# Last layer of a graph network on one core: differences by matmul for ScalarE, waits per eight steps, and register loads behind each product

## The chip, the cores and the metric

The kernel runs on one core of one Trainium2 chip. The metric is the device time of the whole program in microseconds (us), as the median of several runs; lower is better.

## The reference, cut to what matters

Four graph layers run one after another over 100,000 nodes of 32 features and 50,000 edges whose destinations are sorted. The change touches the last layer, and a little of the plan for it that is made two stages earlier. The last layer is a graph convolution with self loops:

```python
dst = jnp.minimum((100000 * uniform(key, (50000,)) ** 2.0).astype(jnp.int32), 99999)   # then sorted
...
deg = jnp.maximum(segment_sum(ones, dst_all), 1.0)[:, None]
inv_sqrt_deg = jax.lax.rsqrt(deg)
h = jnp.einsum('ni,oi->no', feature * inv_sqrt_deg, W)
agg = jax.ops.segment_sum(h[src_all], dst_all, num_segments=n)
out = jax.nn.relu(agg * inv_sqrt_deg + bias)
...
x = x + out
```

So each node gets the sum of `h` over the edges that end in it and over itself. The destinations are 100,000 times the square of a uniform number, so low nodes have many edges and high nodes few. That sets how edge tiles and node tiles interleave below.

## The kernel before, in words

Edges and nodes are padded and cut into NC = 49 chunks. A chunk has 8 edge tiles (392 in all) of 128 edges, and 16 node tiles (784 in all) of 128 nodes. Because the edges are sorted by destination, the pairs of an edge tile and a node tile that touch each other form one path: k.STEPS = 392 + 784 - 1 = 1175 **steps**, each advancing either the edge tile or the node tile by one. A step is one product on TensorE (PE): a 128x128 one-hot matrix (does the run of edges that ends at row p end in node n of this tile?) times 96 columns of terms for the edge tile (3 parts of 32 features). It is an f32 product, and shows in the trace as two MATMUL and two LDWEIGHTS records. It is added in PSUM to the place of the node tile.

Which columns of `terms` and which place in PSUM a step uses is known only at run time. `dve_plan` (L1773 to L1798) works out four lists in an earlier stage (layer2_first): the row (column offset into `terms`), `outs` (offset into PSUM), `chunk` (how many chunks must have arrived) and `unit` (which group of 8 node tiles must have been drained). SyncE stores them to memory (L2015 to L2020); the last layer loads them into SBUF as tiles `rows`, `outs`, `chunk`, `unit` of 16 steps a row. For a product, PE's sequencer must load those numbers from SBUF into registers (TENSOR_LOAD) and form addresses from them (FUSED_REGOPS).

The engines in `layer3` (L2242), each with its own queue:

- **POOL** (GpSimd, L2282) gathers rows of the table by source index into `terms`, 8 indirect DMAs a chunk, 392 in all, and reports each chunk one later (L2278).
- **ACT** (ScalarE) makes the one-hots. Per step it computes the square of (target - column) with `targets` as a per-partition bias (L2301, 128x128, one instruction per step), and per part of 8 steps relu(1 - square) into `hot` (L2309, 128x1024). `hot` has HOTS = 2 blocks of STEP = 16 steps; ACT may refill a block when its products are done (`merged`, counted in blocks of 16).
- **PE** first transposes the step's targets (L2316, 10 times), zeroes the 8 PSUM banks (L2320) and then goes through 74 blocks of 16 steps: two lists of 16 registers (L2238), two single numbers (L2326, L2327), four waits (L2328 to L2331), 16 products (L2334). WINDOW = 32 node tiles (4 units of 8, all 8 banks) are open in PSUM.
- **DVE** (VectorE) copies the transposed targets out of PSUM (L2353), masks the chunks' own terms (L2358), and for each of 98 units of 8 node tiles waits until its last step's block is merged, then reduces, scales, adds the bias, applies relu, selects (L2368 to L2373), clears the place (L2378) and reports it drained.
- **SP** (SyncE) loads lists, own terms and the base of the output, and stores the output (L2405).

The order of the work is that of the program on each queue; nothing is scheduled at run time but by semaphores. The lines around the product:

```python
moving = load_list(pe, f"row{b}", rows[b:b + 1, 0:steps], (NC - 1) * WIDTH + SPAN - F)     # L2324
out = load_list(pe, f"out{b}", outs[b:b + 1, 0:steps], (WINDOW - 1) * P)
arrived = pe.value_load(chunk[b:b + 1, steps - 1:steps], min_val=1, max_val=NC)
free = pe.value_load(unit[b:b + 1, steps - 1:steps], min_val=1, max_val=UNITS)
```

Of the kernel before, what the change touches and what calls it, by code (L numbers as in the profile page):

```python
# [22 lines left out]
P = 128  # L23
# [15 lines left out]
WINDOW = 32  # L39
# [156 lines left out]
def build(nc, d, NC):  # L196
# [4 lines left out]
    with ExitStack() as ctx:  # L201
# [48 lines left out]
        def signal(name, unit=1):  # L250
            return Signal(sem(name), unit)
# [56 lines left out]
        k.hot_half = signal("hot_half")  # L308
        k.merged = signal("merged")
# [25 lines left out]
        k.step_lists = [nc.dram_tensor(f"step_list{n}", (k.PLANS * P,), I32).ap() for n in range(4)]  # L335
# [1417 lines left out]
class StepPlan:  # L1753


    def __init__(self, k, sb):
        self.low, self.count, self.start = sb("low", [P, k.TE]), sb("count", [P, k.TE], F16), sb("start", [P, k.TE])
        self.reached = sb("reached", [P, k.TE])
        self.number = sb("number", [P, k.PLANS])
        self.tiles, self.lasts = sb("tiles", [P, k.PLANS]), sb("lasts", [P, k.PICKS])  # L1760
        self.rows = sb("rows_of_steps", [P, 3, k.PLANS], I32)
        self.outs, self.chunk = sb("outs", [P, k.PLANS], I32), sb("chunk", [P, 2, k.PLANS], I32)
        self.unit, self.steps = sb("unit", [P, k.PLANS], I32), sb("steps", [P, k.PICKS], I32)
# [9 lines left out]
def dve_plan(dve, k, order, plan):  # L1773


    order.settle(dve.tensor_scalar(plan.tiles[:], plan.tiles[:], 1.0, 0.0, ALU.subtract, ALU.max))
    order.note(dve.tensor_copy(k.step_tile[:], plan.tiles[:]))
    order.settle(dve.tensor_copy(plan.rows[:, 0, :], plan.tiles[:]))
    order.settle(dve.tensor_tensor(k.step_node[:], plan.number[:], plan.tiles[:], ALU.subtract))
    order.settle(dve.tensor_copy(plan.unit[:], k.step_node[:]))  # L1780
    order.note(dve.tensor_scalar(plan.outs[:], plan.unit[:], WINDOW - 1, 7, ALU.bitwise_and, ALU.logical_shift_left))
    order.settle(dve.tensor_scalar(plan.unit[:], plan.unit[:], UNIT.bit_length() - 1, None, ALU.arith_shift_right))
    order.note(dve.tensor_scalar(plan.unit[:], plan.unit[:], 1.0, None, ALU.add))
    order.note(dve.tensor_scalar(k.step_node[:], k.step_node[:], float(P), None, ALU.mult))
# [12 lines left out]
    order.settle(dve.tensor_scalar(plan.steps[:], plan.steps[:], STEP.bit_length() - 1, None, ALU.arith_shift_right))  # L1797
    dve.tensor_scalar(plan.steps[:], plan.steps[:], 1.0, None, ALU.add).then_inc(k.planned.sem, 1)  # L1798


def layer2_first(k):
# [3 lines left out]
    with ExitStack() as ctx:  # L1805
# [20 lines left out]
        with nc.Block() as block:  # L1826
# [143 lines left out]
            def _(sp):  # L1970
# [20 lines left out]
                for turn in skewed(NC, LATEST, LEAD):  # L1991
# [23 lines left out]
                    if turn.at == PLANNED + 1:  # L2015
                        sp.wait_ge(*k.planned.at(1))
                        with nc.allow_non_contiguous_dma("a step's number lies on a partition"):
                            for table, data in (*zip(k.step_lists, (plan.rows[:, 0, :], plan.outs[:], plan.chunk[:, 0, :],
                                                                    plan.unit[:])), (k.node_steps, plan.steps[:])):
                                sp.dma_start(table.rearrange("(g p) -> p g", p=P), data).then_inc(k.plan_stored.sem, 16)  # L2020
# [214 lines left out]
def load_list(eng, name, row, top):  # L2235

    registers = [eng.alloc_register(f"{name}_{n}") for n in range(row.shape[1])]
    eng.load(registers, row)  # L2238
    return [bass.RuntimeValue.of_register_unchecked(r).with_bounds(min_val=0, max_val=top) for r in registers]


def layer3(k):  # L2242
# [3 lines left out]
    BASES, UNITS = 3, k.TN // UNIT  # L2246
    WIDTH = PARTS * SPAN
    with ExitStack() as ctx:
# [4 lines left out]
        targets = sb("targets", [P, k.PLANS * P])  # L2253
        rows = sb("rows", [k.BLOCKS, STEP], I32)
        outs = sb("outs", [k.BLOCKS, STEP], I32)
# [17 lines left out]
        with nc.Block() as block:  # L2273
# [16 lines left out]
            def _(act):  # L2290
                act.wait_ge(*k.lists_loaded.at(8))
# [3 lines left out]
                parts = -(-k.STEPS // UNIT)  # L2295
                for part in range(parts + 1):
                    if part < parts:
                        if part >= 2:
                            act.wait_ge(*k.hot_half.at(part - 1))
                        for n in range(part * UNIT, min((part + 1) * UNIT, k.STEPS)):  # L2300
                            last = act.activation(squares[:, n % STEP, :], count[:], ACT.Square, bias=targets[:, n:n + 1], scale=-1.0)  # L2301
                        last.then_inc(k.squared.sem, 1)
                    if part:
                        first, b = (part - 1) * UNIT, (part - 1) * UNIT // STEP
                        at = slice(first % STEP, first % STEP + min(UNIT, k.STEPS - first))
                        if b >= HOTS:
                            act.wait_ge(*k.merged.at(b - HOTS + 1))
                        act.wait_ge(*k.squared.at(part))
# [4 lines left out]
            def _(pe):  # L2313
                pe.wait_ge(*k.lists_loaded.at(8))
                for g in range(k.PLANS):
                    last = pe.transpose(k.banks[:, g * P:(g + 1) * P], shifted[:, g * P:(g + 1) * P], k.ident[:])  # L2316
                last.then_inc(k.turned.sem, 1)
                pe.wait_ge(*k.turned_used.at(1))
                for bank in k.bank:
                    pe.matmul(bank, zeros[:, 0:P], zeros[:], start=True, stop=True)  # L2320
                pe.sem_inc(k.drained.sem, WINDOW // UNIT)
                for b in range(k.BLOCKS):
                    steps = min(STEP, k.STEPS - b * STEP)
                    moving = load_list(pe, f"row{b}", rows[b:b + 1, 0:steps], (NC - 1) * WIDTH + SPAN - F)  # L2324
                    out = load_list(pe, f"out{b}", outs[b:b + 1, 0:steps], (WINDOW - 1) * P)
                    arrived = pe.value_load(chunk[b:b + 1, steps - 1:steps], min_val=1, max_val=NC)  # L2326
                    free = pe.value_load(unit[b:b + 1, steps - 1:steps], min_val=1, max_val=UNITS)  # L2327
# [4 lines left out]
                    for n in range(steps):  # L2332
                        data = terms[:, bass.ds(moving[n], WIDTH)].rearrange("p (t m) -> p t m", t=PARTS)[:, :, 0:F]
                        last = pe.matmul(k.banks[:, bass.ds(out[n], PARTS * F)].rearrange("p (t f) -> p t f", t=PARTS),  # L2334
                                         hot[:, b % HOTS, n, :], data, start=False, stop=True,
                                         skip_group_check=True)
                    last.then_inc(k.merged.sem, 1)

            @block.vector
            def _(dve):  # L2340
# [7 lines left out]
                dve.wait_ge(*k.lists_loaded.at(8))  # L2348
# [12 lines left out]
                for u in range(UNITS):  # L2361
# [4 lines left out]
                    done = dve.value_load(node_steps[u:u + 1, UNIT - 1:UNIT], min_val=1, max_val=k.BLOCKS)  # L2366
# [16 lines left out]
            def _(sp):  # L2383
# [5 lines left out]
                for out, table in zip((rows, outs, chunk, unit), k.step_lists):  # L2389
# [104 lines left out]
```

## Time and profile before

| what | value |
|---|---|
| median of 3 runs | 3510.94 us (3507.84 to 3514.72) |
| profiled execution, its own time | 3516.44 us |
| span of the profiled execution (first to last instruction) | 3514.7 us |
| mean granted TensorE clock | 0.715 |
| busy: PE, PEld, DVE, ACT, POOL | 66%, 50%, 67%, 37%, 70% |
| HBM traffic | 96 GB/s over the span |

PE is TensorE's matmuls, PEld its weight loads (they overlap PE), PEldq PE's sequencer, which executes the register and semaphore instructions and hands products to the engine. Register, branch and semaphore instructions aren't counted as busy. In the rows below "idle before" is the idle time of an engine ahead of a group with what ended it, and "issue" is waiting for nothing that the profile shows. Clock 0.5 is TensorE's lower level, 1.2 GHz; clock 1.0 is 2.4 GHz.

### The profile page before, as it was taken

What the parts mean: (1) busy time and instruction counts of PE and PEld (TensorE: products, weight loads), DVE (VectorE), ACT (ScalarE), POOL (GpSimd) and SP (SyncE); (2) the same over time, 40 slices, a digit from 0 to 9 for tenths busy, and PEclk for the clock granted to TensorE, in tenths of its full rate; (3) what the DMA queues carried; (4) which work ended last, traced back from release to release, by engine and by line L of the source; (5) the groups of instructions that cost most, each with busy time, mean ns of one, the idle gap of its engine ahead of it and who ended that gap; (6) DMA issues with size and microseconds to landing.
All of it is one profiled execution on the core that took longest, in us unless ns stands there. A gap on an engine that the chain in (4) does not pass through costs nothing. (4 is left out here: it accounts for less than half of the span.)

```text
span 3514.7 us, 39423 instructions
## 1 busy us (share of the span) xinstructions
PE 2320.1 (66%) x11274; PEld 1769.4 (50%) x11274; DVE 2351.0 (67%) x5432; ACT 1314.4 (37%) x3317; POOL 2455.5 (70%) x2563
## 2 busy tenths in 40 slices
PE   1895003666657898983667997996666764567776
PEld 0121002444446777762665665664555553567776
DVE  4997864777776667658994442337888873256677
ACT  0000322333322332321222332333333325699997
POOL 5777776777766777753887777776777767777740
PEclk9997555555556877875668998995665555678777
DMA  5101643445542232221233549444444436122221
GB/s 111 27 14 42 170 123 98 130 133 136 136 108 55 68 68 68 64 56 44 82 85 115 153 143 117 150 143 121 117 118 115 119 90 181 35 56 68 68 69 55
DMA packets 276744, 338.38 MB, mean 96 GB/s; under 512 B 66161, under 2 KB 162164, under 8 KB 276508
## 3 DMA queue, kind: packets, MB, share of 16 engines
q1 hardware_dynamic: 200946, 296.09, 27.5%
q0 software_dynamic: 75584, 39.74, 9.7%
q8 instruction: 97, 1.59, 0.2%
q14 instruction: 117, 0.96, 0.1%
HBM read 185.99 MB, written 150.00 MB: 96 GB/s over the span
## 5 line engine op out<-in xcount | busy, mean ns | idle before, releaser
L2334 PE MATMUL banks<-l_terms,l_hot 128*128 x2350 | 393.8, 346 | 197.3 <-POOLq L2278 55.9
L424 POOL DMA_INDIRECT dest_ring<-x,dst_index x392 | 394.9, 1007 | 155.6 <-issue 118.9
L2334 PEld LDWEIGHTS banks<-l_terms,l_hot 128*128 128x128 f32 x2350 | 381.9, 259 | 209.9 <-issue 209.9
L2282 POOL DMA_INDIRECT l_terms<-table,table_index x392 | 371.8, 948 | 136.7 <-issue 108.5
L424 POOL DMA_INDIRECT l2b_ring<-table2b,table_index x392 | 377.3, 962 | 128.1 <-issue 119.2
L424 POOL DMA_INDIRECT l1a_ring<-table,table_index x392 | 372.2, 949 | 135.1 <-issue 119.2
L424 POOL DMA_INDIRECT l2a_ring<-table,table_index x392 | 373.3, 952 | 122.5 <-issue 119.2
L424 POOL DMA_INDIRECT l_ring<-table,src_index x392 | 370.0, 944 | 126.1 <-issue 119.2
L2301 ACT ACTIVATE l_squares<-l_count,l_targets 128x128 bf16<-128x128 f16 x1175 | 359.0, 388 | 8.3 <-DVEq L2354 3.6
L1189 PE MATMUL banks<-ident,l_n_rows 128*128 128x128 f32 x196 | 53.1, 426 | 247.1 <-ACT l_n_rows L1157 247.1
L2368 DVE TENSOR_REDUCE banks<-banks 128x256 f32<-128x512 f32 x98 | 68.1, 695 | 190.6 <-PE banks L2334 190.5
L2309 ACT ACTIVATE l_hot<-l_squares,l_one 128x1024 f32<-128x1024 bf16 x147 | 166.6, 1133 | 67.0 <-PE banks L2334 67.0
L1189 PEld LDWEIGHTS banks<-ident,l_n_rows 128*128 128x128 f32 x196 | 43.6, 259 | 248.3 <-ACT l_n_rows L1157 248.3
L1005 DVE TENSOR_SCALAR dest_hot_lo<-dest_iota_lo,dest_lo 128x784 bf16<-128x784 f16 x392 | 168.1, 429 | 0.0
L469 PE MATMUL banks<-ident,l_rows 128*128 128x128 f32 x98 | 33.5, 445 | 170.0 <-ACT l_rows L1146 170.0
L957 ACT ACTIVATE state<-dest_ring 128x256 f32<-128x256 f32 x49 | 20.0, 413 | 328.0 <-DMA dest_ring<-x,dst_index 296.2
L1369 ACT ACTIVATE l1a_rows<-l1a_ring 128x256 f32<-128x256 f32 x49 | 20.4, 416 | 316.7 <-DMA l1a_ring<-table,table_index 316.7
L1057 PE MATMUL banks<-dest_hot_lo,dest_hot_hi 128*128 128x392 bf16 x392 | 133.7, 341 | 5.0
L1058 PE MATMUL banks<-dest_hot_lo,dest_hot_hi 128*128 128x392 bf16 x392 | 129.6, 331 | 0.0
L1404 PE MATMUL banks<-attn_parts,l1a_hidden 128*128 128x4 f32 x784 | 112.1, 275 | 14.6 <-ACT l1a_hidden L1382 14.5
L1404 PEld LDWEIGHTS banks<-attn_parts,l1a_hidden 128*128 128x128 f32 x784 | 110.0, 224 | 21.8 <-ACT l1a_hidden L1382 21.3
L1923 PE MATMUL banks<-l2a_n_kept,w1r 128*128 128x512 f32 x196 | 99.0, 628 | 27.2 <-ACT l2a_n_out L1860 27.1
(402 smaller groups left out, 6448.7 us busy)
## 6 DMA issues: line engine op xcount, KB each, us to landing
table<-dest_table SPq DMA_DIRECT2D x49, 264.0 KB, 3.4
l_n_h<-table SPq DMA_DIRECT2D x49, 264.0 KB, 3.0
dest_xin<-x SPq DMA_DIRECT2D x49, 256.0 KB, 3.0
l_n_x<-x SPq DMA_DIRECT2D x49, 256.0 KB, 4.0
nodes_after<-l_n_x SPq DMA_DIRECT2D x49, 256.0 KB
table<-l_n_out SPq DMA_DIRECT2D x49, 256.0 KB, 2.9
l1a_attr<-edge_attr SPq DMA_DIRECT2D x49, 256.0 KB
edge_gaps<-l1a_gap SPq DMA_DIRECT2D x49, 256.0 KB
```

Source lines behind the costliest of these rows:

```text
L424: pool.indirect_dma_start(out=ring[:, slot, q, :], out_offset=None, in_=table, in_offset=bass.IndirectOffsetOnAxis(ap=index[:, n * Q + q:n ...
L1005: dve.tensor_scalar(hot_lo[:, q, :], iota_lo[:], lo[:, at], None, ALU.is_equal).then_inc(k.onehot.sem, 1)
L1057: pe.matmul(counts[0], hot_hi[:, q, :], hot_lo[:, q, 0:half], start=False, stop=False)
L1058: pe.matmul(counts[1], hot_hi[:, q, :], hot_lo[:, q, half:JN], start=False, stop=False).then_inc(k.counted.sem, 1)
L1189: last = pe.transpose(n_columns[:, part * P:(part + 1) * P], n_rows[:].rearrange("p n f -> p (n f)")[:, part * P:(part + 1) * P], k.ident[:])
L1404: last = pe.matmul(logit[:, h * Q + j * 4:h * Q + j * 4 + 4], hidden[:, m.place, part, j * SPAN + h * P:j * SPAN + (h + 1) * P], k.attn_pa ...
L1923: last = pe.matmul(n_hid[j][:], k.w1r[:, j * P:(j + 1) * P], n_kept[:, c.place, :], start=True, stop=True)
L2282: pool.indirect_dma_start(out=term(c, 0)[:, q * F:(q + 1) * F], out_offset=None, in_=k.t3, in_offset=bass.IndirectOffsetOnAxis(ap=k.table_ ...
L2301: last = act.activation(squares[:, n % STEP, :], count[:], ACT.Square, bias=targets[:, n:n + 1], scale=-1.0)
L2309: act.activation(hot[:, b % HOTS, at, :], squares[:, at, :], ACT.Relu, bias=one[:], scale=-1.0).then_inc(k.hot_half.sem, 1)
L2334: last = pe.matmul(k.banks[:, bass.ds(out[n], PARTS * F)].rearrange("p (t f) -> p t f", t=PARTS), hot[:, b % HOTS, n, :], data, start=Fals ...
L2368: order.settle(dve.tensor_reduce(own, sums[:, :, 0:2 * F].rearrange("p n (t f) -> p n f t", t=2), AX, ALU.add))
```

## The change

- WINDOW is 24 instead of 32: 3 units of 8 node tiles are open in PSUM (banks 0 to 5). Banks 6 and 7 (`apart`) are used for something new.
- **Differences by PE.** The transposes and the copies of `targets` go away. Per four steps (a QUAD) PE makes (target - column) for ACT with two bf16 products of 128x512: `edges16` times a piece of the identity, each of its columns repeated 128 times, and a product of ones with `minus_node` (the columns' numbers, negated, in one partition). ACT squares 128x512 out of PSUM in one instruction per four steps, where it had one of 128x128 per step.
- **Waits per eight steps.** PE's waits and `merged` go by parts of 8 steps; ACT's and DVE's waits for `merged` and the plan for it (`node_steps`) accordingly.
- **Addresses behind each product.** `load_list` (16 registers at once, twice a block of 16) goes away. Row and place of a step are stored side by side (`step_pairs`), and behind each product PE loads the two registers of the step eight ahead. The two single numbers for the waits are loaded once a part, behind its fourth product. At the end of a part PE makes the differences of the two quads of the part four ahead.
- `dve_plan` works out the place modulo 24 with four more small instructions and one changed.

```diff
-WINDOW = 32
+WINDOW = 24
+QUAD = 4
...
-    order.note(dve.tensor_scalar(plan.outs[:], plan.unit[:], WINDOW - 1, 7, ALU.bitwise_and, ALU.logical_shift_left))
+    order.note(dve.tensor_scalar(plan.outs[:], plan.unit[:], 7, None, ALU.logical_shift_left))
     order.settle(dve.tensor_scalar(plan.unit[:], plan.unit[:], UNIT.bit_length() - 1, None, ALU.arith_shift_right))
+    order.settle(dve.tensor_scalar(plan.place[:], plan.unit[:], 171.0, None, ALU.mult))
+    order.settle(dve.tensor_scalar(plan.place[:], plan.place[:], 9, None, ALU.arith_shift_right))
+    order.settle(dve.tensor_scalar(plan.place[:], plan.place[:], float(WINDOW * P), None, ALU.mult))
+    order.note(dve.tensor_tensor(plan.outs[:], plan.outs[:], plan.place[:], ALU.subtract))
...
# ACT
-                act.wait_ge(*k.turned_used.at(1))
...
-                        for n in range(part * UNIT, min((part + 1) * UNIT, k.STEPS)):
-                            last = act.activation(squares[:, n % STEP, :], count[:], ACT.Square, bias=targets[:, n:n + 1], scale=-1.0)
-                        last.then_inc(k.squared.sem, 1)
+                        for quad in range(part * UNIT // QUAD, min((part + 1) * UNIT // QUAD, QUADS)):
+                            act.wait_ge(*k.hot_made.at(quad + 1))
+                            at = slice(quad * QUAD % STEP, quad * QUAD % STEP + QUAD)
+                            act.activation(squares[:, at, :], apart[quad % 2].rearrange("p (s n) -> p s n", n=P), ACT.Square
+                                           ).then_inc(k.squared.sem, 1)
...
# PE
+                def apart_of(quad):
+
+                    at = quad * QUAD % P
+                    if quad >= 2:
+                        pe.wait_ge(*k.squared.at(quad - 1))
+                    pe.matmul(apart[quad % 2], edges16[:, quad * QUAD // P, :], spread(ident16[:, at:at + QUAD], QUAD, P),
+                              start=True, stop=False)
+                    pe.matmul(apart[quad % 2], ones16[:], minus_node[:], start=False, stop=True).then_inc(k.hot_made.sem, 1)
...
+                for quad in range(2 * quads):
+                    apart_of(quad)
+                def addresses(step):
+
+                    b, n = step // STEP, step % STEP
+                    moving, out = (pe.alloc_register(f"{name}{step}") for name in ("moving", "out"))
+                    pe.load([moving, out], pairs[b:b + 1, n, :])
...
+                def needs(part):
...
+                    return (pe.value_load(chunk[b:b + 1, n:n + 1], min_val=1, max_val=NC),
+                            pe.value_load(unit[b:b + 1, n:n + 1], min_val=1, max_val=UNITS))
+
+                following, (arrived, free) = [addresses(step) for step in range(UNIT)], needs(0)
+                for part in range(PARTS_OF_HOT):
+                    now, following = following, []
                     pe.wait_ge(k.masked.sem, arrived)
                     pe.wait_ge(k.arrived.sem, arrived)
                     pe.wait_ge(k.drained.sem, free)
-                    pe.wait_ge(*k.hot_half.at(b * STEP // UNIT + -(-steps // UNIT)))
+                    pe.wait_ge(*k.hot_half.at(part + 1))
+                    for n, (moving, out) in enumerate(now):
+                        step = part * UNIT + n
...
+                        if n + 1 == len(now):
+                            last.then_inc(k.merged.sem, 1)
+                        if step + UNIT < k.STEPS:
+                            following.append(addresses(step + UNIT))
+                        if n == 3 and part + 1 < PARTS_OF_HOT:
+                            arrived, free = needs(part + 1)
+                    for quad in range((part + 4) * UNIT // QUAD, min((part + 5) * UNIT // QUAD, QUADS)):
+                        apart_of(quad)
...
# DVE, once, ahead of the products
+                order.note(dve.memset(minus_node[:], 0.0))
+                order.note(dve.memset(ones16[:], 1.0))
+                order.note(dve.tensor_copy(ident16[:], k.ident[:]))
+                order.settle(dve.tensor_scalar(edges16[:].rearrange("p g n -> p (g n)"), shifted, -1.0, float(P), ALU.max, ALU.min))
+                order.settle(dve.tensor_scalar(minus_node[0:1, :, :], count[0:1, :].unsqueeze(1).to_broadcast([1, QUAD, P]),
+                                               -1.0, None, ALU.mult))
+                dve.sem_inc(k.turned.sem, 1)
...
-                dve.wait_ge(*k.turned.at(1))
-                for g in range(0, k.PLANS, 4):
-                    width = min(4, k.PLANS - g) * P
-                    order.settle(dve.tensor_copy(targets[:, g * P:g * P + width], k.bank[g // 4][:, 0:width]))
-                dve.sem_inc(k.turned_used.sem, 1)
```

## Rows read from the trace of the kernel before

**Rows 1.** The page's chain that ended last, by line.
```profile
ACT l_squares L2301 6%; POOL l_terms L2282 4%; ACT l_hot L2309 3%; DMA l_terms<-table,table_index 1%; PE banks L2334 1%; DVE banks L2368 0%; DVE banks L2378 0%; DVE l_base L2373 0%; DVE banks L2369 0%; DVE banks L2371 0%; DVE l_t L2370 0%; DVEq L2366 0%; POOLq L2278 0%; DVEq L2376 0%; POOLq L2067 0%
```

**Rows 2.** Busy time by stretches of the last layer; the header names the columns.
```profile
core 0: us, PE busy (x) PEld busy (x) DVE busy (x) ACT busy (x) POOL busy (x), PEclk, DMA share, GB/s
2899.00:2921.60 22.60, 5.99 (x18) 3.04 (x18) 7.43 (x17) 12.21 (x34) 17.14 (x18) 0.50 0.82 247
2921.60:3100.00 178.40, 97.54 (x512) 94.99 (x512) 61.66 (x111) 113.33 (x291) 135.39 (x142) 0.65 0.32 83
3100.00:3480.00 380.00, 278.88 (x1728) 270.21 (x1728) 261.32 (x470) 373.69 (x964) 219.20 (x233) 0.78 0.25 65
```

**Rows 3.** Groups by line of the last layer, 2899 to 3515 us (busy, mean ns, idle before).
```profile
L2334 PE MATMUL banks<-l_terms,l_hot 128*128 x2350 | 393.8, 346 | 197.3 <-POOLq L2278 55.9 <-ACT l_hot L2309 49.6 <-DVE banks L2378 35.9
L2301 ACT ACTIVATE l_squares<-l_count,l_targets 128x128 bf16<-128x128 f16 x1175 | 359.0, 388 | 8.3 <-DVEq L2354 3.6
L2309 ACT ACTIVATE l_hot<-l_squares,l_one 128x1024 f32<-128x1024 bf16 x147 | 166.6, 1133 | 67.0 <-PE banks L2334 67.0
```

**Rows 4.** Line L2334 from 3298 to 3305 us: ns min/median/max, first and last start.
```profile
L2334 PE MATMUL banks<-l_terms,l_hot x32: 275/275/345, 3298.9 to 3302.4; 128*128 x32
L2334 PEldq FUSED_REGOPS  x16: 55/55/60, 3298.8 to 3300.9; - x16
```

**Rows 5.** Lines L2238, L2330 and L2331 in the same stretch.
```profile
L2238 PEldq TENSOR_LOAD <-l_rows x1: 1130/1130/1130, 3301.1 to 3301.1; - x1
L2238 PEldq TENSOR_LOAD <-l_outs x1: 1130/1130/1130, 3302.3 to 3302.3; - x1
L2330 PEldq EVENT_SEMAPHORE  x1: 51/51/51, 3298.6 to 3298.6; - x1
L2331 PEldq EVENT_SEMAPHORE  x1: 51/51/51, 3298.7 to 3298.7; - x1
```

**Rows 6.** Lines L2326, L2327 and L2330, first block, 2909 to 2922 us.
```profile
L2326 PEldq TENSOR_LOAD <-l_chunk x1: 313/313/313, 2913.0 to 2913.0; - x1
L2327 PEldq TENSOR_LOAD <-l_unit x1: 303/303/303, 2913.7 to 2913.7; - x1
L2330 PEldq EVENT_SEMAPHORE  x1: 51/51/51, 2914.3 to 2914.3; - x1
```

**Rows 7.** Lines L2238 and L2327 over the whole trace.
```profile
L2238 PEldq TENSOR_LOAD <-l_outs x74: 1083/1130/1539, 2911.8 to 3500.3; - x74
L2327 PEldq TENSOR_LOAD <-l_unit x74: 302/310/433, 2913.7 to 3502.2; - x74
```

**Rows 8.** Line L2334 over the whole trace, and L2405.
```profile
L2334 PE MATMUL banks<-l_terms,l_hot x2350: 274/327/526, 2921.6 to 3504.7; 128*128 x196
L2405 SPq DMA_DIRECT2D out<-l_base x49: 332/332/338, 2990.7 to 3512.2; - x49
```

**Rows 9.** Line L2320, and line L2334 from 3291 to 3297 us.
```profile
L2320 PE MATMUL banks<-l_zeros x8: 609/634/634, 2910.3 to 2913.3; 128*128 128x512 bf16 x8
L2334 PE MATMUL banks<-l_terms,l_hot x27: 384/421/523, 3291.3 to 3296.9; 128*128 x27
```

**Rows 10.** ScalarE groups by line and form (busy, mean ns, idle before).
```profile
L1845 ACT ACTIVATE l2a_n_hidden<-banks,columns 128x512 f32<-128x512 f32 x98 | 61.9, 683 | 66.4 <-PE banks L1923 66.4
```

**Rows 11.** Lines L2282 and L1784.
```profile
L2282 POOL DMA_INDIRECT l_terms<-table,table_index x392: 940/944/1184, 2899.0 to 3389.0; - x196
L1784 DVE TENSOR_SCALAR step_node<-step_node x1: 160/160/160, 2100.9 to 2100.9; 128x10 f32<-128x10 f32 x1
```

**Rows 12.** Lines L2316 and L2353, ahead of the products.
```profile
L2316 PE MATMUL banks<-ident,l_hot x10: 421/421/477, 2905.8 to 2907.8; 128*128 128x128 f32 x10
L2353 DVE COPY l_targets<-banks x3: 424/692/693, 2908.3 to 2909.8; 128x512 f32<-128x512 f32 x2, 128x256 f32<-128x256 f32 x1
```

More of the change, by code:

```diff
@@ L308, in build @@
         k.hot_half = signal("hot_half")
+        k.hot_made = signal("hot_made")
         k.merged = signal("merged")
@@ L2017, in _ @@
                         with nc.allow_non_contiguous_dma("a step's number lies on a partition"):
-                            for table, data in (*zip(k.step_lists, (plan.rows[:, 0, :], plan.outs[:], plan.chunk[:, 0, :],
-                                                                    plan.unit[:])), (k.node_steps, plan.steps[:])):
+                            pairs = k.step_pairs.rearrange("(g p) two -> p g two", p=P)
+                            for n, data in enumerate((plan.rows[:, 0, :], plan.outs[:])):
+                                sp.dma_start(pairs[:, :, n], data).then_inc(k.plan_stored.sem, 16)
+                            for table, data in (*zip(k.step_lists, (plan.chunk[:, 0, :], plan.unit[:])), (k.node_steps, plan.steps[:])):
                                 sp.dma_start(table.rearrange("(g p) -> p g", p=P), data).then_inc(k.plan_stored.sem, 16)
@@ L2232, in layer2_second @@
     close_ring(k.e_stored, NC, 1)
[L2235 to L2239, printed above, removed]
 def layer3(k):
@@ L2252, in layer3 @@
         count = sb("count", [P, P], F16)
-        targets = sb("targets", [P, k.PLANS * P])
-        rows = sb("rows", [k.BLOCKS, STEP], I32)
-        outs = sb("outs", [k.BLOCKS, STEP], I32)
+        edges16 = sb("edges16", [P, k.PLANS, P], BF16)
+        ident16 = sb("ident16", [P, P], BF16)
+        minus_node = sb("minus_node", [P, QUAD, P], BF16)
+        ones16 = sb("ones16", [P, P], BF16)
+        apart = [k.bank[6], k.bank[7]]
+        pairs = sb("pairs", [k.BLOCKS, STEP, 2], I32)
         chunk = sb("chunk", [k.BLOCKS, STEP], I32)
@@ L2313, in _ @@
             def _(pe):
[L2314 to L2319, printed above, removed]
+                pe.wait_ge(*k.lists_loaded.at(7))
+                def apart_of(quad):
[5 more added lines that the diff above has]
+                    pe.matmul(apart[quad % 2], ones16[:], minus_node[:], start=False, stop=True).then_inc(k.hot_made.sem, 1)
@@ L2320, in _ @@
+                pe.wait_ge(*k.turned.at(1))
+                for bank in k.bank[0:WINDOW * P // LINE]:
                     pe.matmul(bank, zeros[:, 0:P], zeros[:], start=True, stop=True)
                 pe.sem_inc(k.drained.sem, WINDOW // UNIT)
[L2322 to L2327, printed above, removed]
+                quads = STEP // QUAD
@@ new lines, in _ @@
+                for quad in range(2 * quads):
[4 more added lines that the diff above has]
+                    pe.load([moving, out], pairs[b:b + 1, n, :])
+                    return (bass.RuntimeValue.of_register_unchecked(moving).with_bounds(min_val=0, max_val=(NC - 1) * WIDTH + SPAN - F),
+                            bass.RuntimeValue.of_register_unchecked(out).with_bounds(min_val=0, max_val=(WINDOW - 1) * P))
@@ new lines, in needs @@
+                def needs(part):
+                    last = min((part + 1) * UNIT, k.STEPS) - 1
+                    b, n = last // STEP, last % STEP
+                    return (pe.value_load(chunk[b:b + 1, n:n + 1], min_val=1, max_val=NC),
[3 more added lines that the diff above has]
+                    now, following = following, []
@@ L2330, in _ @@
                     pe.wait_ge(k.drained.sem, free)
-                    pe.wait_ge(*k.hot_half.at(b * STEP // UNIT + -(-steps // UNIT)))
[L2332 to L2337, printed above, removed]
+                    pe.wait_ge(*k.hot_half.at(part + 1))
+                    for n, (moving, out) in enumerate(now):
+                        step = part * UNIT + n
+                        data = terms[:, bass.ds(moving, WIDTH)].rearrange("p (t m) -> p t m", t=PARTS)[:, :, 0:F]
+                        last = pe.matmul(k.banks[:, bass.ds(out, PARTS * F)].rearrange("p (t f) -> p t f", t=PARTS),
+                                         hot[:, step // STEP % HOTS, step % STEP, :], data, start=False, stop=True, skip_group_check=True)
+                        if n + 1 == len(now):
[6 more added lines that the diff above has]
+                        apart_of(quad)
             @block.vector
@@ L2388, in _ @@
                 sp.dma_start(count[:], d["count_up"][0:P].partition_broadcast(P)).then_inc(k.lists_loaded.sem, 16)
-                for out, table in zip((rows, outs, chunk, unit), k.step_lists):
+                sp.dma_start(pairs[:], k.step_pairs[0:k.BLOCKS * STEP, :].rearrange("(b s) two -> b s two", s=STEP)
+                             ).then_inc(k.lists_loaded.sem, 16)
+                for out, table in zip((chunk, unit), k.step_lists):
                     sp.dma_start(out[:], table[0:k.BLOCKS * STEP].rearrange("(b s) -> b s", s=STEP)
```

22 lines of the change are left out of this document (12 added, 10 removed).

## The prediction

> **What bounds the kernel now.** First the page's chain that ended last: its largest lines are the two of ScalarE in the last layer, with the gathers between them [rows 1]. Then the stretches of that layer: between 3100 and 3480 us ACT is busy 373.7 of 380 us, PE 279, and the clock is 0.78; before 3100 nothing is full, and POOL is busiest [rows 2]. Then the groups: 1175 squares of 388 ns and 147 relus of 1133 ns are ACT's work, and 67 us of its idle time end with PE's products [rows 3]. So ACT sets the pace in the middle. The products start between 2921.6 and 3504.7 us [rows 8]: 583 us for 147 parts of 8 steps, 4.0 us a part.
>
> Then I looked at what is not counted as busy: PE's sequencer. In the stretch from 3298.8 us at full clock the products of a block are started in 3.5 us and their 16 address computations (FUSED_REGOPS) in 2.1 us, 0.14 us each with the handing over of the product [rows 4]. Right behind come the two loads of 16 registers, 1.13 us each, at 3301.1 and 3302.3: 1.2 us apart, so the second begins 0.06 us after the first ends, although it needs nothing from it [rows 5]. The two single loads and their checks take from 2913.0 to 2914.3, 1.3 us [rows 6]. Then 0.2 us for two semaphore instructions 0.1 apart (3298.6, 3298.7, first address 3298.8) [rows 4, 5]. So a block of 16 steps costs the sequencer 2.2 + 2.4 + 1.3 + 0.2 = 6.1 us, 3.05 us a part. That is just below the 4.0 us now taken.
>
> **The change part by part.** *ScalarE.* Eight squares of 128x128 become two of 128x512 out of PSUM. The trace has no such square; the nearest row is an ACTIVATE of 128x512 from PSUM, 683 ns [rows 10]. A part costs 2 x 0.68 + 1.13 = 2.5 us at most. ACT leaves the path.
>
> *Addresses.* Per step there is now one load of two registers. The trace has loads of one (310 ns) and of 16 (1130 ns) [rows 7]: (1130 - 310)/15 = 55 ns a register and some 255 ns that each load costs however short. Two registers: 365 ns, and 0.06 to the next instruction, 0.425 us. Eight a part: 3.40 us, where the long lists cost 1.2 us a part. Its lower bound is a load whose fixed part is hidden, 0.11 us; its upper 0.48 us, with slow loads (the single ones reach 433 ns [rows 7]).
>
> *Address computation and product.* As before, 8 x 0.14 = 1.12 us [rows 4].
>
> *The two numbers for the waits.* Now once per 8 steps: 1.3 us a part, was 0.65 [rows 6].
>
> *Waits.* Also once per 8 steps: 0.2 us a part, was 0.1. Behind these waits stand all later products and the differences for ACT; I expect none to block, since what they wait for is finished earlier at the new pace.
>
> *Differences.* Two quads a part, each one wait (0.1 us) and two products to hand over, some 0.1 us (below the 0.14 of an address and product): 0.4 us a part; bounds 0.2 and 0.8. On the array: the 512-column bf16 products start at 2910.3 to 2913.3, eight of them, 0.43 us each at clock 0.50 [rows 2, 9]; four a part are 1.7 us. The f32 products start 0.215 us apart at half clock (27 in 5.6 us) [rows 9] and 0.113 at full (32 in 3.5 us) [rows 4]. A part needs 16 x 0.215 + 1.7 = 5.15 us of the array at half clock, and 1.8 + 0.85 = 2.65 us at full.
>
> *Sum of the sequencer:* 3.40 + 1.12 + 1.30 + 0.20 + 0.40 = **6.4 us a part**, over both array figures. The queue ahead of the array is filled by this same sequencer, so reading eight steps ahead hides the delay of a load but not the time that it occupies the sequencer. 147 x 6.4 = 941 us; the last part has no loads and the last four no differences, -6 us: 935 us.
>
> *Ahead of the products.* Ten transposes and three copies go (2905.8 to 2910.5) [rows 12]; DVE's five small instructions take their place, even. Then eight quads alternate with ACT, 1.1 us each, and eight loads and the two numbers follow, 3.4 + 1.3 us: about 13.7 us from 2911, first product at 2925 (was 2921.6 [rows 8]).
>
> *Gathers.* 392 in 490 us [rows 11], 10.0 us per chunk of 8. Destinations are squares of uniform numbers, so chunk c has about 8 + 0.33(2c + 1) steps. At 0.8 us a step only chunks of under 12.5 steps, the first seven, take less than a gather; they are done at 2969, before PE at 2925 + 72 x 0.8 = 2983. Nothing added.
>
> *WINDOW 24, DVE.* A unit costs DVE some 3.5 us and comes every 1.5 parts, 9.6 us; nothing waits. `dve_plan`: four more instructions of 160 ns [rows 11], under 1 us, beside other work; at worst 1 us. The list transfers are as many descriptors as before.
>
> *Tail.* From the last product at 3504.7 to the span's end, 10 us [rows 8], unchanged.
>
> Span: 2925 + 935 + 10 = 3870 us. The profiled execution reports 1.7 us over its span and is 5.5 us above the median of the runs, so on the median's scale the forecast is **3866 us**, slower by 10%.
>
> **Rule against trace.** The loads of rows 5 run strictly one after the other, and an address computation always stands between a load and the next product here. The Trainium skill, "Advanced Engine Details and Errata", section "Sequencer and Instruction Queues", says that control instructions execute in the sequencer's microcode, but also that other engine instructions can be read and queued meanwhile. No row shows an engine instruction handed over during a load. By the first half the sum stands; by the second some of it would overlap, the second rival below.
>
> **Rivals.** *1. Loads occupy nothing, and the clock is high: faster.* If a short load lets the sequencer go on, a part costs 1.12 + 1.3 + 0.2 + 0.4 = 3.0 us and the array 2.65 at full clock, ACT 2.5. At 0.38 us a step the gathers pace all chunks of under 26 steps, up to c = 27: they end at 2899 + 280 = 3179, and the other 695 steps take 265 us, with the start of a chunk falling inside a part some 10 more: 3454 + 10, on the median's scale 3460 us. It decides where a part takes under 3.6 us. For it: ACT, now full, is relieved. Against it: rows 5 and the 0.50 clock at the start of the layer. 0.06.
> *2. Handing over beside the load.* If the 0.085 us of a step that is not address computation (0.14 - 0.055 [rows 4]) lay under the load, 8 x 0.085 = 0.7 us a part would go, 100 us: 3766 us. By the Trainium skill's rule above it would come out so if the product could be read before its addresses; the program's order speaks against it. 0.12.
> *3. Loads hidden, array at half clock.* Then a part costs 5.15 us of the array, 757 us, with some 15 us of waits for early gathers: 2925 + 772 + 10, about 3703 us. For it: half clock is what idle stretches got. Against it: as 1. 0.08.
> *4. The change does not do what it says:* the pace stays at the gathers' and DVE's, 3511. 0.02.
> The forecast itself: 0.72.
>
> **How the numbers follow.** Upper bounds of the unknown costs: 8 x 0.48 for the loads and 0.8 for the differences make 7.26 us a part, 1061 us, and about 3990; the 5.15 us of rival 3 make 3700. The range 3700 to 3990 takes in the forecast, rival 2 and rival 3 and leaves out 8%, and what misses of sizes I allow for. A measurement of this kernel can tell a change of about 0.2% from none. Faster 0.06, same 0.01 and slower 0.93 follow from rival 1, half of rival 4, and the rest.
>
> **What would show it.** In the profile after: TENSOR_LOADs of pairs, 1175 of them, of 350 to 380 ns, each followed within 0.07 us; products starting in pairs 0.5 to 0.6 us apart with the array idle between, put down to "issue"; ACT's busy share in the layer about 40%, waiting for PE; some 6.4 us from one `merged` to the next, the same early and late; DVE waiting for PE. It is wrong if loads take under 0.2 us or lie beside address computations, if the products run back to back, or if another stage than the last layer changes by over 5 us.

## The result, and the profile after

The changed kernel takes 4041.28 us (median of 4, 4039.55 to 4043.19) against 3511.83 us: a ratio of 1.1506, 95% interval 1.1491 to 1.152. The forecast of 3866 us had the direction and the place right and the size too small; 4041 lies above its range of 3700 to 3990.

The page after, the chain that ended last by engine and by line (answers to [rows 1]):

```profile
PE 17%; issue 7%; POOL 3%; DMA 1%; DVE 0%; POOLq 0%; DVEq 0%
PE banks L2363 12%; POOL l_terms L2289 3%; PE banks L2327 3%; PE banks L2329 2%; DMA l_terms<-table,table_index 1%; DVE banks L2405 0%; DVE banks L2415 0%; DVE l_base L2410 0%; DVE banks L2406 0%; DVE banks L2408 0%; DVE l_t L2407 0%; POOLq L2285 0%; DVEq L2403 0%; DVEq L2413 0%; POOLq L2077 0%
```

ScalarE is gone from it; the products stand first, and "issue" has 7% of the span. The same stretches as in [rows 2], busy time by engine, after:

```profile
core 0: us, PE busy (x) PEld busy (x) DVE busy (x) ACT busy (x) POOL busy (x), PEclk, DMA share, GB/s
2921.60:3100.00 178.40, 136.96 (x463) 94.02 (x469) 46.91 (x83) 52.85 (x72) 134.93 (x143) 0.61 0.25 65
3100.00:3480.00 380.00, 289.60 (x977) 201.04 (x993) 109.58 (x193) 109.97 (x148) 212.59 (x226) 0.61 0.14 33
3480.00:4020.00 540.00, 411.88 (x1388) 286.18 (x1411) 183.28 (x324) 157.11 (x211) 0.00 (x0) 0.61 0.09 27
```

From 3100 to 3480 us the array now runs 977 matmuls, those of the differences included, where it ran 1728 of products alone. ACT fell from 373.7 to 110.0 us of busy time. PE's busy time is no sign that it is full: the clock is 0.61 and each record is longer. And the pace is the same with and without gathers (POOL is idle after 3480), so it isn't they. The groups of the last layer (answers to [rows 3]):

```profile
L2363 PE MATMUL banks<-l_terms,l_hot 128*128 x2350 | 643.2, 410 | 258.0 <-issue 246.6 <-POOLq L2285 6.1 <-DVE l_terms L2395 0.4
L2308 ACT ACTIVATE l_squares<-banks 128x512 bf16<-128x512 f32 x294 | 175.2, 597 | 785.1 <-PE banks L2329 535.0 <-remote 250.0
L2316 ACT ACTIVATE l_hot<-l_squares,l_one 128x1024 f32<-128x1024 bf16 x147 | 167.4, 1139 | 4.1 <-PE banks L2363 4.1
```

246.6 of 258.0 us of the products' idle time end with nothing that the profile shows. It is the sequencer: from 3100 to 3480 us the pauses of over 0.2 us between its instructions add up to 3.0 us (40.3 in the kernel before), so it is hardly ever idle. Its instructions from 3300.6 to 3308.3 us, one part (L2342 the pairs, L2350 the first of the two numbers for the waits, L2358 the first wait, L2363 the address computations; ns min/median/max, first and last start):

```profile
L2342 PEldq TENSOR_LOAD <-l_pairs x8: 548/558/562, 3300.8 to 3306.3; - x8
L2350 PEldq TENSOR_LOAD <-l_chunk x1: 311/311/311, 3306.9 to 3306.9; - x1
L2358 PEldq EVENT_SEMAPHORE  x1: 51/51/51, 3303.7 to 3303.7; - x1
L2363 PEldq FUSED_REGOPS  x9: 55/55/60, 3300.6 to 3308.2; - x9
```

Nine address computations are eight steps: 3308.2 - 3300.6 = 7.6 us a part. A load of two registers takes 0.55 us, not the 0.365 of the forecast. It holds for all of them, and the products' first and last start give the same 7.6 us a part (1117 us / 147):

```profile
L2342 PEldq TENSOR_LOAD <-l_pairs x1175: 527/548/733, 2907.7 to 4027.6; - x196
```
```profile
L2363 PE MATMUL banks<-l_terms,l_hot x2350: 274/421/525, 2914.4 to 4031.6; 128*128 x196
```

**Does anything pass a load?** Behind the last product of a part comes a load, and behind that, in the program, the differences, whose addresses are fixed. That load, and PE's weight loads around it (start, us):

```profile
L2342 PEldq TENSOR_LOAD <-l_pairs x1: 554/554/554, 3303.1 to 3303.1; - x1
```
```profile
3303.04 0.50 PEld L2363 LDWEIGHTS banks<-l_terms,l_hot 128*128 128x128 f32 x2 [0.46 <-issue]
3303.65 0.10 PEld L2327 LDWEIGHTS banks<-l_ident,l_edges 128*128 128x128 bf16 x1
```

The weight load of the difference starts at 3303.65, when the load has ended (3303.07 + 0.55 = 3303.62). The same holds in all 143 parts that make differences: the first weight load of a difference starts 24 to 26 ns after the end of the load ahead of it. So nothing was handed over during these loads; what had been handed over before ran on. The Trainium skill, "Advanced Engine Details and Errata", section "Sequencer and Instruction Queues", has it that other engine instructions can be read and queued while a control instruction executes; for the loads of registers here these rows don't agree, and the measurement decides. The four products of a part's two differences are handed over in 0.08 us, between 3303.62 and the next wait at 3303.70.

### The profile page after: what moved, and what is told of

Its sections match the earlier page's. It is cut to its first block and busy times, and to the rows that moved or that the text cites. A ratio compares the mean times of both kernels' runs of the same rounds, so it can differ in the third digit from the quotient of the medians.

```text
span 4037.7 us, 41407 instructions
## 1 busy us (share of the span) xinstructions
PE 2779.5 (69%) x11801; PEld 1980.3 (49%) x11850; DVE 2356.9 (58%) x5438; ACT 1129.2 (28%) x2436; POOL 2453.4 (61%) x2563
## 5 line engine op out<-in xcount | busy, mean ns | idle before, releaser
L2363 PE MATMUL banks<-l_terms,l_hot 128*128 x2350 | 643.2, 410 | 258.0 <-issue 246.6
L2363 PEld LDWEIGHTS banks<-l_terms,l_hot 128*128 128x128 f32 x2350 | 531.1, 296 | 436.5 <-issue 423.1
L2405 DVE TENSOR_REDUCE banks<-banks 128x256 f32<-128x512 f32 x98 | 68.6, 700 | 716.8 <-PE banks L2363 716.8
L2308 ACT ACTIVATE l_squares<-banks 128x512 bf16<-128x512 f32 x294 | 175.2, 597 | 785.1 <-PE banks L2329 535.0
L2327 PE MATMUL banks<-l_ident,l_edges 128*128 128x512 bf16 x294 | 177.7, 604 | 12.7 <-issue 10.4
L2316 ACT ACTIVATE l_hot<-l_squares,l_one 128x1024 f32<-128x1024 bf16 x147 | 167.4, 1139 | 4.1 <-PE banks L2363 4.1
L2329 PE MATMUL banks<-l_minus_node,l_ones 128*128 128x512 bf16 x246 | 154.0, 626 | 0.0
```

The source lines that it names most:

```text
L2308: act.activation(squares[:, at, :], apart[quad % 2].rearrange("p (s n) -> p s n", n=P), ACT.Square).then_inc(k.squared.sem, 1)
L2316: act.activation(hot[:, b % HOTS, at, :], squares[:, at, :], ACT.Relu, bias=one[:], scale=-1.0).then_inc(k.hot_half.sem, 1)
L2327: pe.matmul(apart[quad % 2], edges16[:, quad * QUAD // P, :], spread(ident16[:, at:at + QUAD], QUAD, P), start=True, stop=False)
L2329: pe.matmul(apart[quad % 2], ones16[:], minus_node[:], start=False, stop=True).then_inc(k.hot_made.sem, 1)
L2363: last = pe.matmul(k.banks[:, bass.ds(out, PARTS * F)].rearrange("p (t f) -> p t f", t=PARTS), hot[:, step // STEP % HOTS, step % STEP, :] ...
```

## The experiments

Theory: the loads hold PE's sequencer. Rivals: the array with its differences and its half clock; the finer waits; the smaller window. All ratios are to the kernel before, measured on the same chip.

**One part of the change alone (e4_pairs_only).** The kernel before, with

```diff
-                    moving = load_list(pe, f"row{b}", rows[b:b + 1, 0:steps], (NC - 1) * WIDTH + SPAN - F)
-                    out = load_list(pe, f"out{b}", outs[b:b + 1, 0:steps], (WINDOW - 1) * P)
...
+                        if b * STEP + n + UNIT < k.STEPS:
+                            following.append(addresses(b * STEP + n + UNIT))   # pe.load([moving, out], pairs[b:b + 1, n, :])
```

> The kernel before with one part of the change alone: the loads of two registers behind each product, eight steps ahead, in place of the two loads of 16 a block. Squares by ScalarE, WINDOW 32 and waits per 16 steps stay. Theory (sequencer): a block of 16 steps costs 16 x 0.75 + 1.3 + 0.2 = 13.5 us, 74 blocks 999 us, 3925 us in all (3880 to 3970): nearly all of the loss comes back. Rival (differences or the finer waits cost it): stays within 60 us of 3511.

Measured 3944.80 us, ratio 1.1229 (1.1211 to 1.1248). This is inside the theory's range: 433 of the 530 us come from the loads of two alone. The other 96 us are not split by a run. By the costs above the two numbers for the waits, loaded 147 times instead of 74, would be 73 x 1.3 = 95 us, the finer waits 73 x 0.2 = 15 us and handing over the differences 147 x 0.08 = 12 us; this estimate of 122 us is somewhat more than was measured.

**The loads put together again (e2_one_load_a_part).** The changed kernel, with

```diff
-                    pe.load([moving, out], pairs[b:b + 1, n, :])
+                    pe.load(registers, pairs[b:b + 1, n:n + steps, :].rearrange("b s two -> b (s two)"))   # 16 registers, once a part
```

> The changed kernel with the 16 addresses of a part loaded by one load behind the fourth product of the part before, instead of eight loads of two. All else stays. Theory (sequencer): a part costs it 1.1 + 1.2 + 1.3 + 0.2 = 3.8 us, and the array (2.7 us at full clock, 5.2 at half) comes into play: 4.3 us a part, 3560 us in all, 3490 to 3700. Rival (the array with its differences sets the pace of the changed kernel): stays near 4041.

Measured 3555.08 us, ratio 1.0125 (1.0108 to 1.0142), 5 us from the theory's figure and far from the rival's 4041. The addresses cost as much here as in the kernel before, so all the rest of the change together (differences, smaller window, finer waits, twice as many single numbers, ScalarE relieved) costs 43 us. The load and the stretch of the middle, as above:

```profile
L2343 PEldq TENSOR_LOAD <-l_pairs x147: 1104/1134/1407, 2909.2 to 3538.9; - x147
```
```profile
3100.00:3480.00 380.00, 279.46 (x1939) 226.76 (x1940) 236.21 (x418) 204.50 (x290) 214.10 (x227) 0.99 0.23 59
```

The array runs 1939 matmuls where it ran 977, and the clock is 0.99 instead of 0.61. Only the loads differ between the two kernels: the clock followed the pace of the products and did not set it. At 0.99 the array is busy for 279 of 380 us and is no bound. A part takes 3.9 us here (774 steps in the 380 us), close to the sequencer's 3.8.

**More for the array (e3b_differences_twice).**

```diff
+                    pe.matmul(apart[quad % 2], edges16[:, quad * QUAD // P, :], spread(ident16[:, at:at + QUAD], QUAD, P),
+                              start=True, stop=True)
```

> The changed kernel with the first product of each difference made twice, once closed and once again from scratch: two more 128x512 bf16 products a part on the array and next to nothing on the sequencer. Theory (sequencer): no more than 10 us slower than 4041, as the array is idle between products. Rival (array): 147 x 2 x 0.43 = 126 us slower at half clock, 4167.

Measured 4044.41 us, ratio 1.1505 (1.1487 to 1.1522), where the changed kernel has 1.1506. The same stretch of the middle:

```profile
3100.00:3480.00 380.00, 307.72 (x1093) 194.08 (x1091) 111.02 (x197) 111.52 (x150) 215.35 (x228) 0.68 0.14 33
```

294 more products of 512 columns cost nothing that can be measured, and 396 steps are done in these 380 us, where the changed kernel does 397. The clock rose a little with them, from 0.61 to 0.68. The array is not the bound.

**What a load costs by its length.** *e1_lengths* put loads of 1 to 16 registers and four products behind loads ahead of the layer.

> The kernel before, with loads added on PE's sequencer ahead of the first product of the last layer: four each of 1, 2, 3, 4, 8, 12 and 16 registers, then four times a load of 16 followed by a 128x512 product of zeros with fixed addresses (banks that are cleared right after). Theory (a load holds the sequencer for a fixed time, larger from two registers on, plus some 40 ns a register): 0.31 us for 1, 0.55 for 2, 0.59, 0.64, 0.80, 0.97, and 1.13 for 16, each next one starting 0.06 us after the end; each product of zeros starts only after the load ahead of it has ended and the next load after that. Rival (a price linear from one register): 0.365 for 2, and the 0.55 of the changed kernel comes from its surroundings. Rival (handing over beside a load): a product of zeros starts while the load behind it in the program has begun and the load ahead has not ended.

It told nothing of them: nothing uses their registers, and none of these loads is in the trace (3516.91 us in one run). *e5_load_lengths* took real addresses, the length changing from part to part:

```diff
+                LENGTHS = (1, 2, 4, 6, 8, 16)
...
+                        length = LENGTHS[part % len(LENGTHS)]
+                        if n % max(1, length // 2) == 0:
+                            following += addresses(part + 1, n, length)
```

> The changed kernel, where the addresses of the next part are loaded by loads of 1, 2, 4, 6, 8 or 16 registers, in turn from part to part. Theory (a fixed time that is larger from two registers on, plus 41 ns a register): 0.31 us for 1, 0.55 for 2, 0.64 for 4, 0.72 for 6, 0.80 for 8, 1.13 for 16; parts of 8.5, 7.5, 5.4, 4.8, 4.3 and 3.8 us, 3763 us in all. Rival (linear from one register, 0.255 + 0.055 n, and the pair's 0.55 is due to its place right behind a product): 0.48, 0.59, 0.70 plus 0.19 for their place, so 0.67, 0.78, 0.89 for 4, 6 and 8.

3781.65 us in one run. Some of its loads: of one register; then of two, of four, of six (the first of a row of `pairs`, then the second, which begins at byte 24 of the row), and of eight:

```profile
L2349 PEldq TENSOR_LOAD <-l_pairs x1: 320/320/320, 3205.3 to 3205.3; - x1
```
```profile
L2351 PEldq TENSOR_LOAD <-l_pairs x1: 564/564/564, 3214.1 to 3214.1; - x1
L2351 PEldq TENSOR_LOAD <-l_pairs x1: 354/354/354, 3221.7 to 3221.7; - x1
L2351 PEldq TENSOR_LOAD <-l_pairs x1: 860/860/860, 3226.0 to 3226.0; - x1
L2351 PEldq TENSOR_LOAD <-l_pairs x1: 1541/1541/1541, 3227.5 to 3227.5; - x1
L2351 PEldq TENSOR_LOAD <-l_pairs x1: 611/611/611, 3231.8 to 3231.8; - x1
```

Both expectations fell. Four registers (0.35 us) are cheaper than two (0.56), and six cost 0.86 or 1.54. The rule became visible only with the next run, also a miss.

**18 registers in one load (e6_eighteen).** Two numbers for the waits behind the 16 addresses, checked but no longer loaded by themselves:

```diff
-        pairs = sb("pairs", [k.BLOCKS, STEP, 2], I32)
-        chunk = sb("chunk", [k.BLOCKS, STEP], I32)
-        unit = sb("unit", [k.BLOCKS, STEP], I32)
+        packed = sb("packed", [k.BLOCKS, STEP // UNIT, 2 * UNIT + 2], I32)
```

> The changed kernel with one load of 18 registers a part: its 16 addresses and the two numbers for its waits, which keep their checks. Theory (sequencer): 1.1 + 1.3 + 0.6 + 0.2 = 3.2 us a part, under the 4.0 of the kernel before; gathers hold up the first third: 3480 us, 3450 to 3520, faster than before. Rival (what is left is the array with its differences at a middling clock, or the chain over the window of 24): stays at the 3555 of one load of 16 a part.

Measured 3712.07 us, ratio 1.0558 (1.0543 to 1.0572), which is neither the theory's 3480 nor the rival's 3555. Two neighbouring loads:

```profile
L2342 PEldq TENSOR_LOAD <-l_packed x1: 1596/1596/1596, 3302.6 to 3302.6; - x1
L2342 PEldq TENSOR_LOAD <-l_packed x1: 4613/4613/4613, 3306.2 to 3306.2; - x1
```

They take turns. The first begins at byte 0 of the row, the second at byte 72, no multiple of 16. One rule fits all that was read: **80 ns, 264 ns for each group of four registers that begins at a multiple of 16 bytes, and 238 ns for every other register.** The groups are counted from the first register of the load: six registers at byte 24 hold an aligned four at byte 32 and still cost six single ones. So a load that begins at a multiple of 16 bytes goes by fours, and any other goes one by one. Here are the medians over all loads of e5 and e6 (18 registers):

| registers | begins at byte | rule, us | measured, us |
|---|---|---|---|
| 1 | any | 0.32 | 0.31 |
| 2 | multiple of 16 / not | 0.56 / 0.56 | 0.55 / 0.54 |
| 4 | multiple of 16 | 0.34 | 0.34 |
| 6 | 0 / 24 | 0.82 / 1.51 | 0.84 / 1.51 |
| 8 | multiple of 16 | 0.61 | 0.60 |
| 16 | 0 | 1.14 | 1.13 |
| 18 | 0 / 72 | 1.61 / 4.36 | 1.63 / 4.52 |

The three numbers of the rule were drawn from these same loads, so the table does not test it. The next two runs do.

**The rule, tested (e10_four_instead_of_two, e9_twenty).** The changed kernel, loading twice as much behind each product:

```diff
-                    pe.load([moving, out], pairs[b:b + 1, n, :])
+                    pe.load([moving, out, *more], pairs[b:b + 1, n, :])   # four registers; rows of 16 bytes
```

> The changed kernel with a load of four registers behind each product instead of two; the last two repeat the first and are not used. More is loaded, and nothing else changes. Theory (aligned groups of four): 0.344 us a load instead of 0.548, 1.63 us a part less, 240 us: 3801 us, 3780 to 3820. Rival (a fixed time from two registers on, plus some 40 ns a register, as written for the first runs): 0.63 us, 96 us slower, 4137.

Measured 3811.15 us, ratio 1.0838 (1.0822 to 1.0855): 230 us less by loading more, inside the theory's 3780 to 3820, where the rival had 4137. And 20 registers instead of 18, so that each row is 80 bytes:

> The kernel of one load of 18 registers a part, with two more registers that only repeat the last two: 20 registers, 80 bytes, so that each part's row begins at a multiple of 16 bytes. Theory (the sequencer fetches aligned groups of four registers at 264 ns each and all others one by one at 238 ns, plus 80 ns): 1.40 us for the load, where 18 took 1.6 and 4.3 to 4.9 in turn; 1.1 + 1.5 + 0.6 + 0.2 = 3.4 us a part; 3500 us in all, 3470 to 3530. Rival (longer loads than 16 are slow by themselves): 3712 or more.

Measured 3518.02 us, ratio 1.0003 (0.9994 to 1.0012), inside the theory's 3470 to 3530: two registers more than in e6, which nothing uses, take off 194 us. The loads of the one and of the other:

```profile
L2342 PEldq TENSOR_LOAD <-l_pairs x1175: 327/336/840, 2910.4 to 3799.3; - x196
```
```profile
L2342 PEldq TENSOR_LOAD <-l_packed x147: 1357/1396/1957, 2914.7 to 3504.0; - x147
```

**Blocks of 16 with the differences (e8_blocks_of_16, e8b_blocks_earlier).** What are the differences worth without the small loads? One load of 32 registers, waits and `merged` per block; in the first version all four quads of the block two ahead come after the block's last product, in the second two come after its eighth:

```diff
-                    for quad in range((b + 2) * quads, min((b + 3) * quads, QUADS)):
-                        apart_of(quad)
+                        if (n + 1) % UNIT == 0:
+                            part = b * STEP // UNIT + n // UNIT + 4
+                            for quad in range(part * UNIT // QUAD, min((part + 1) * UNIT // QUAD, QUADS)):
+                                apart_of(quad)
```

> The change with its differences by PE and WINDOW 24, but with waits, merged and loads by blocks of 16 steps as before (one load of 32 registers ahead of a block in place of two of 16). Theory (sequencer): 2.2 + 1.8 + 1.3 + 0.2 = 5.5 us for 16 steps, the array at full clock 5.3: 3480 us, 3440 to 3540; the differences alone, without the loads behind each product, make the kernel faster or leave it. Rival (differences or the smaller window cost time by themselves): over 3555.

> The kernel with differences by PE and blocks of 16, with the first two quads of differences of a block made after its eighth product and the other two after its last. Theory (what cost the version with all four behind the block was the chain of differences, square and relu that a block then waited for): the sequencer's 6.1 us and the array's 5.3 to 7 for 16 steps set the pace, 3480 us, 3450 to 3530. Rival (the window of 24 with blocks of 16 costs the time): stays at 3810.

Measured 3809.78 us (1.0829, 1.0814 to 1.0844) and 3691.99 us (1.0498, 1.0483 to 1.0512). Both theories missed; the rival of the first (over 3555) came true, that of the second (3810) did not. The sequencer is not the bound here: its pauses of over 0.2 us add up to 190 and 163 of the 380 us from 3100 to 3480. Waits from 3100 to 3700 us of the first and from 3100 to 3600 of the second (us in total, times, longest):

```profile
PE banks L2353 <- ACT l_hot L2316: 134.5, 40, 3.5
```
```profile
PE banks L2353 <- DVE banks L2403: 135.6, 42, 3.6
PE banks L2353 <- ACT l_hot L2316: 6.1, 3, 2.1
```

In the first, ACT's relu of a block stands in its queue behind a square whose difference PE makes only at the end of the block before; the second removed that wait (6.1 us), and the one behind it came out: PE waits for DVE to clear places (L2403). So a window of 24 with blocks of 16 waits for the drain. That is read from the waits; no run changes the window alone. With the same window and waits per eight steps such waits are next to nothing (0.3 us from 3100 to 3540 us in e2), and in the changed kernel there are none. The forecast had costed the window at nothing, rightly, for that pace.

**Squares by ScalarE, all else as in e9 (e12_squares_by_scalar).**

```diff
-                            act.activation(squares[:, at, :], apart[quad % 2].rearrange("p (s n) -> p s n", n=P), ACT.Square
+                            last = act.activation(squares[:, n % STEP, :], count[:], ACT.Square, bias=targets[:, n:n + 1], scale=-1.0)
```

> The kernel with one aligned load of 20 registers a part, but with ScalarE making the squares step by step as in the kernel before; WINDOW 24 and waits per part stay. It tells what the differences by PE are worth once the loads cost little. Theory (ScalarE at 3.5 us a part against the sequencer's 3.4): 15 to 30 us slower than 3518, 3540. Rival (without the differences the array is free and the kernel gains): under 3510.

Measured 3518.00 us, ratio 1.0005 (0.9996 to 1.0014), as with the differences by PE (1.0003). The theory's 15 to 30 us didn't come, and the rival's gain neither. Busy in the middle with squares by ACT, then with differences by PE:

```profile
3100.00:3480.00 380.00, 291.65 (x1671) 275.70 (x1669) 255.22 (x456) 366.76 (x944) 214.24 (x227) 0.74 0.24 64
```
```profile
3100.00:3480.00 380.00, 304.38 (x2076) 246.82 (x2110) 257.30 (x462) 225.04 (x318) 215.94 (x229) 0.99 0.24 65
```

Where ACT makes the squares it is busy for 367 of 380 us, and yet it isn't what the products wait for: among the waits of that stretch none of the products' ends with ACT, and ACT itself waits for products:

```profile
ACT l_hot L2309 <- PE banks L2345: 9.7, 10, 1.7
```

The sequencer's pauses of over 0.2 us add up to 18.7 us in the one and 16.3 in the other, so in both it sets the pace, 3.65 and 3.61 us a part, and ScalarE's 3.5 (367 us for 834 steps) lie just below. Relieving ScalarE brought nothing for that reason.

**A little less on the sequencer (e11_chunk_per_sixteen).** e9 with the chunk's number checked and waited for on every second part only:

```diff
+                        arrived = NC if part + 2 >= PARTS_OF_HOT else None if part % 2 else nc.s_assert_within(...)
```

> The kernel with one aligned load of 20 registers a part, where the chunk's number is checked and waited for once per two parts (16 steps) and the unit's per part. Theory (the sequencer still sets the pace): 0.23 to 0.3 us less on every second part, 17 to 22 us less than 3518, 3498, a little faster than the kernel before; waiting for the chunk of 16 steps gives some back in the first third: 3490 to 3515. Rival (gathers and array set it): within 5 us of 3518.

Measured 3503.47 us, ratio 0.9964 (0.9951 to 0.9978), inside the theory's 3490 to 3515: 15 us less than e9, and the only version here that beats the kernel before, by 0.4%. Together with e2, e9 and e10, each step that takes time off the sequencer shows.

## Why the prediction was wrong in size

- **The bound: right.** The sequencer sets 7.6 us a part, ScalarE leaves the path, the array waits for "issue"; e2, e3b and e4 show it from three sides.
- **The step that failed: the price of a load of two registers.** I drew a straight line from one register (310 ns) to 16 (1130 ns) and read 365 ns at two, 0.425 us with the 0.06 to the next instruction, and put its upper bound at 0.48 us by the slow single loads. It is 548 ns, 0.61 us with the step to the next instruction. Both ends of that line were right, but 16 is a multiple of four and one is not, so the line crossed a step. 1175 x 0.183 = 215 us, more than the whole miss of 175 us against the forecast. The bound was drawn from the spread of another length, which says nothing of the length asked for.
- **The differences on the sequencer: too dear.** Forecast 0.4 us a part, measured 0.08 (3303.62 to 3303.70). A wait ahead of a product with fixed addresses has no sequencer instruction of its own in this trace. That is 0.32 us a part too much, 47 us, and it hid a part of the other error.
- **Sum again:** 8 x (0.14 + 0.55 + 0.06) + 1.3 + 0.2 + 0.08 = 7.6 us, measured 7.6; x 147 = 1117 us between the first and the last product, forecast 935.
- **Ahead and behind:** first product at 2914.4, forecast 2925; 8 us of that lie in the earlier stages (the first gather starts at 2891.1 here and 2899.0 before, and between 2890.1 and 2899.0 over the kernels of this study). The cause of these 8 us is open. They are over the 5 us that I had named as a sign against me, but the kernel before alone ran in 3507 to 3524 us over these sessions, so that sign was set too fine. Behind the last product 6.1 us instead of 10. So 3870 - 11 + 182 - 4 = 4037, the span measured.
- **Squares by ACT:** forecast at most 683 ns each, measured 597.
- **Rival 1** (loads hold nothing) is out by e4 and by the 7.6 us a part. **Rival 3** (the array at half clock) is out by e2 and e3b: at 0.99 of the clock the array does twice the matmuls, and more of them cost nothing. **Rival 2** (handing over beside the load) is out by the 24 to 26 ns: not even a product that needs no address from a load is handed over during it. **Rival 4** (no change of pace) is out by the result.

## What to carry to other kernels

When an engine idles on "issue", count its sequencer's instructions: loads, checks, waits and address computations add up in order, and reading ahead hides their delay but not their time. Products already handed over hide them only as long as they last: in the kernel before, products started until 3302.4 us beside the load that began at 3301.1, and then the array stood still from 3302.7 to 3305.6 us, through the other loads [rows 4, 5]. Price an instruction by one of the same form; a line between two lengths may cross a step. And where one engine is full in the profile, price what would set the pace behind it: here the sequencer, at 3.05 us a part by its sum, stood close behind ScalarE in the middle stretch, where a part took 3.5 us (864 steps in 380 us), and the best version that relieves ScalarE gained 0.4%.

## What I had not expected of the hardware

A load of registers goes by aligned fours: two registers 548 ns, four at a multiple of 16 bytes 336 to 354, 18 registers 1596 ns or 4613 ns by their address alone, 20 registers 1396 ns. And a granted clock of 0.61 with a slow sequencer rose to 0.99 when the same products came closer together (e2), without any change to them.
